# Layer 0's one-hot blocks go through DRAM to layer 3, which loads them where VectorE built them

## The chip, the cores and the metric

The kernel is written for Trainium2 and runs on one NeuronCore. The metric is the device time of one execution in microseconds. Times shown with no other unit are microseconds.

## What is computed

Four layers of message passing on one graph of 6250 nodes and 100000 edges, each layer added to the node features and normalised:

```python
edge_index = jnp.stack([src, dst])
x = _layernorm(x + _L0_gnn_ref(x, edge_attr_16, edge_attr_4, ..., edge_index), axis=-1)
x = _layernorm(x + _L1_gnn_ref(x, edge_attr_3, edge_attr_64, ..., edge_index), axis=-1)
x = _layernorm(x + _L2_gnn_ref(x, node_vec1, edge_attr_16, edge_attr_4, src, dst, ...), axis=-1)
x = _layernorm(x + _L3_gnn_ref(x, node_vec1, src, dst, edge_attr_4, edge_attr_64, ...), axis=-1)
```

Layer 3 in short (layers 1 and 2 have the same shape; layer 0 adds an attention over the edges of a node):

```python
hid = jax.nn.silu(edge_scalars @ fc_w1 * _inv(R))
w = hid @ fc_w2 * _inv(FC_HID)
w1, w2, w3, w4, w5 = jnp.split(w, [64, 128, 160, 192], axis=-1)
es, ev = h_s[edge_src], h_v[edge_src]
m_s1 = w1 * es * e0
m_s2 = w4 * jnp.einsum('eci,ei->ec', ev, e1) * _inv(3)
m_v1 = (w2 * es)[:, :, None] * e1[:, None, :]
m_v2 = w3[:, :, None] * ev * e0[:, :, None]
m_v3 = w5[:, :, None] * jnp.cross(ev, e1[:, None, :]) * _inv(2)
agg_s = jax.ops.segment_sum(mid_s, edge_dst, num_segments=n) * inv_nn
agg_v = jax.ops.segment_sum(mid_v, edge_dst, num_segments=n) * inv_nn
```

Layers 0, 2 and 3 sum over the edges by destination, layer 1 by source.

## The kernel before

A first stage sorts the edges twice, by blocks of 128 destination nodes and of 128 source nodes, and writes one record per edge to DRAM: `rec_dst` in destination order, `rec_src` (written during layer 0) in source order. Each block's edges are padded to full pairs of 128-edge groups (`G` = 2), so that a pair belongs to one block. There are 440 pairs (`NP`), and every edge loop runs over them in order, four to an iteration of a hardware loop (`QP` = 110 iterations; `i` is the iteration, `u` the pair in it). A pair is called a step here. All tiles of a step have 128 partitions, one edge each, times two groups.

The sum over a block's edges is a matmul with a one-hot block: `oh[:, u]`, 128 edges x 2 groups x 128 nodes of float32, holds 1 where the edge's place in the block (the first word of a record in destination order) is the node's. Layers 0, 2 and 3 use the same records in the same order, so that their one-hot blocks are equal; `oh` has four slots.

**Layer 0** (`layer0_edges`) is a pipeline of five stages: at each step the engines work on stage a of pair u, b of u-1, c of u-2, d of u-3 and e of u-4. VectorE builds the one-hot block in stage a (`one_hot`, line 2047, one instruction for each group, from SBUF), TensorE turns it (line 1809), ScalarE makes a mask of it in stage b (line 1724) and TensorE sums with it in stage e (line 1792). SyncE's queue loads a pair's records (line 875) and edge features (line 876) as soon as the pair four before has passed stage c (waits at 1598 and 1600, on VectorE's line 1970 and ScalarE's line 848). After every second pair, in the first 98 of 110 iterations, it also copies rows for the second sort (lines 1608, 1610, 1611), which GpSimd scatters by indirect DMA (line 1634). GpSimd gathers the source rows (line 1647) and does part of the products on its own (lines 836 to 839).

**Layers 1, 2 and 3** share `edge_loop`. A step is:
- SyncE: records (line 875) and features (line 876), four slots; it waits for the product of the pair four before (line 925) and ScalarE's part of it (line 927).
- GpSimd: two indirect gathers of 128 source rows (line 949) into `shared`, after the records have landed.
- TensorE: the features of the pair three ahead are transposed (line 1014) and go through the first layer (1018), the weights of the pair two ahead are made (1024), and this pair's block sums are two matmuls with `oh` (1032), written between the former.
- ScalarE: copies features (962), activates (967), scales the weights (973, layers 2 and 3) and multiplies by the axes (983).
- VectorE (`product`): lines 1079 to 1108, the compare at line 1094 among them, with `keep` (1119) adding the sums of the pair three before to the block's row in SBUF.

Between the edge loops `node_pass` does the work per node; its stores of skip rows are at line 1492.

Of the kernel before, what the change touches and what calls it, by code (L numbers as in the profile page):

```python
# [11 lines left out]
P = 128  # L12
G = 2
# [52 lines left out]
def build(nc, ins, out, N, E, CH):  # L66
# [8 lines left out]
    with ctx:  # L75
# [39 lines left out]
        QP = NP // 4  # L115
# [3 lines left out]
        tables = [nc.dram_tensor(f"table{n}", (NB * P, 224 if n in (1, 3) else F), fp32).ap() for n in range(4)]  # L119
        skips = [nc.dram_tensor(f"skip{n}", (NB * P, 192), fp32).ap() for n in range(4)]  # L120
        rec_dst_v = rec_dst.rearrange("(i u p g) r -> i u p g r", u=4, g=G, p=P)
        rec_src_v = rec_src.rearrange("(i u p g) r -> i u p g r", u=4, g=G, p=P)
# [756 lines left out]
        def edge_loop(L):  # L879
# [20 lines left out]
            products = [tp[:, 0], tp[:, 1], gat.rearrange("p u g f -> p (u g f)")[:, 0:G * TPW].rearrange(  # L900
                "p (g f) -> p g f", g=G), shared[:, 3136:3136 + G * TPW].rearrange("p (g f) -> p g f", g=G)]
            pE, pH, ramp = BK[0][:, 0:128], BK[0][:, 128:256], BK[1][:, 0:P]
            pW, pS = [BK[2], BK[3]], BK[4:8]
# [12 lines left out]
            with nc.Block() as block:  # L916
                @block.sync
                def _(sp):
                    start(sp)

                    def records(i, u, first=False):
# [6 lines left out]
                        load_records(sp, L, i, u, rec_in[u].h)  # L928

                    for u in range(4):  # L930
                        records(0, u, True)
                    with sp.Fori(1, QP) as i:
                        for u in range(4):
                            records(i, u)

                @block.gpsimd
# [71 lines left out]
                def _(pe):  # L1008
# [18 lines left out]
                    def sums(i, u, g):  # L1027
                        if g == 0:
                            pe.wait_ge(tp_ready.h, tp_ready.done(i, u))
                            pe.wait_ge(axes_done.h, axes_done.done(i, u))  # L1030
                            pe.wait_ge(kept.h, kept.free(i, u, 4))
                        done = nc.tensor.matmul(pS[u][:, 0:TW], oh[:, u, g, :], products[u][:, g, 64:64 + TW],  # L1032
                                                start=g == 0, stop=g == G - 1)
                        if g == G - 1:
                            done.then_inc(summed.h, 1)
# [23 lines left out]
                def _(ve):  # L1059
# [7 lines left out]
                    def product(i, u, ahead):  # L1067
# [21 lines left out]
                        else:  # L1089
# [3 lines left out]
                        done.then_inc(vy_ready.h, 1)  # L1093
                        nc.vector.tensor_tensor(oh[:, u], ramp.unsqueeze(1).to_broadcast([P, G, P]),
                                                rec[:, u, :, L.key:L.key + 1].to_broadcast([P, G, P]), ALU.is_equal)
                        ve.wait_ge(vy_ready.h, vy_ready.done(i, u))
# [410 lines left out]
        def layer0_edges(L):  # L1507
# [3 lines left out]


            rec_in = [mark(f"rec_in{u}", 32 * QP) for u in range(4)]
            gat_in = [mark(f"gat_in{u}", 32 * QP) for u in range(4)]
# [74 lines left out]
            with nc.Block() as block:  # L1589
                @block.sync  # L1590
                def _(sp):
# [11 lines left out]
                    def src_rows(i, h, first=False):  # L1603
# [7 lines left out]
                        sp.dma_start(srow[:, h, :, 68:74], held).then_inc(src_rows_in[h], 16)  # L1611

                    for u in range(4):
                        records(0, u, True)
                        if u % 2:
                            src_rows(0, u // 2, True)
                    with sp.Fori(1, SQ) as i:
                        for u in range(4):
                            records(i, u)
                            if u % 2:  # L1620
                                src_rows(i, u // 2)
                    with sp.Fori(SQ, QP) as i:
                        for u in range(4):
                            records(i, u)

                @block.gpsimd
# [241 lines left out]
                def _(ve):  # L1868
# [172 lines left out]
                    def one_hot(i, u):  # L2041
                        s4 = u % 4
                        ve.wait_ge(rec_in[s4].h, rec_in[s4].at(i * 32 + 32))

                        ve.wait_ge(summed.h, summed.free(i, u, 4))
                        for g in range(G):
                            last = nc.vector.tensor_scalar(oh[:, s4, g, :], iota1[:, :], rec[:, s4, g, 0:1], None,
# [146 lines left out]
```

## Time and profile before

| | us |
|---|---|
| median of 3 runs | 11576.72 |
| lowest and highest | 11572.08, 11643.26 |
| profiled execution, its own time | 11571.02 |
| its span, first to last instruction | 11569.1 |

The profile is of one execution. A row's busy time counts the instructions of an engine, not its waits; TensorE's matmuls overlap and their ends are modelled. Edge loops run from about 1760 to 6070 us (layer 0), 6090 to 7690 (layer 1), 7990 to 9620 (layer 2) and 9780 to 11390 (layer 3).

### The profile page before, as it was taken

What the parts mean: (1) busy time and instruction counts of PE and PEld (TensorE: products, weight loads), DVE (VectorE), ACT (ScalarE), POOL (GpSimd) and SP (SyncE); (2) the same over time, 40 slices, a digit from 0 to 9 for tenths busy, and PEclk for the clock granted to TensorE, in tenths of its full rate; (3) what the DMA queues carried; (4) which work ended last, traced back from release to release, by engine and by line L of the source; (5) the groups of instructions that cost most, each with busy time, mean ns of one, the idle gap of its engine ahead of it and who ended that gap; (6) DMA issues with size and microseconds to landing.
All of it is one profiled execution on the core that took longest, in us unless ns stands there. A gap on an engine that the chain in (4) does not pass through costs nothing. (4 is left out here: it accounts for less than half of the span.)

```text
span 11569.1 us, 247299 instructions
## 1 busy us (share of the span) xinstructions
PE 9345.7 (81%) x47028; PEld 6396.0 (55%) x47029; DVE 8792.8 (76%) x31963; ACT 6940.0 (60%) x26312; POOL 6489.8 (56%) x9546
## 2 busy tenths in 40 slices
PE   5246318999999999999988888887888888888887
PEld 2123217888888888888874444455333335444445
DVE  5168308999999999999978988864555556888885
ACT  0000117888888888888865555544666666666664
POOL 4630567777777777777535555532554553555551
PEclk7579559999999999999989999976998999999996
DMA  6310221111111111111123333331222223333333
GB/s 234 100 48 0 85 77 35 36 36 37 36 36 36 37 36 36 36 36 34 20 44 85 85 85 82 81 60 39 51 51 50 53 51 68 85 81 85 84 85 58
DMA packets 1597878, 692.02 MB, mean 60 GB/s; under 512 B 1378318, under 2 KB 1469386, under 8 KB 1597642
## 3 DMA queue, kind: packets, MB, share of 16 engines
q0 software_dynamic: 219136, 411.56, 14.3%
q1 hardware_dynamic: 1365416, 274.29, 12.8%
q10 hardware_dynamic: 13218, 4.99, 0.2%
q8 instruction: 37, 0.61, 0.0%
q14 instruction: 71, 0.58, 0.0%
HBM read 515.04 MB, written 171.77 MB: 59 GB/s over the span
## 5 line engine op out<-in xcount | busy, mean ns | idle before, releaser
L949 POOL DMA_INDIRECT shared<-table,rec x2640 | 2560.1, 970 | 2324.6 <-issue 1047.2
L1024 PE MATMUL bank<-w_fc,hT 128*128 128x448 f32 x2640 | 1314.4, 581 | 203.7 <-ACT hT L967 118.7
L1032 PE MATMUL bank<-tp,oh 128*128 128x480 f32 (+1 forms) x2640 | 1344.8, 593 | 117.7 <-issue 62.0
L817 POOL DMA_INDIRECT rec_dst<-ACC x784 | 771.4, 984 | 957.9 <-issue 846.6
L983 ACT ACTIVATE tp<-tp,rec 128x64 f32<-128x64 f32 x3960 | 1016.7, 336 | 191.5 <-DVE tp L1079 103.5
L1018 PEld LDWEIGHTS bank<-efT,w_fc 128*128 128x128 f32 (+1 forms) x2640 | 464.6, 195 | 1085.6 <-ACT efT L962 640.2
L1683 ACT ACTIVATE shared<-bank 128x512 f32<-128x512 f32 x1760 | 943.3, 586 | 123.1 <-PE bank L1758 82.3
L1647 POOL DMA_INDIRECT gat<-table,rec x880 | 892.6, 1014 | 220.2 <-issue 199.3
L1634 POOL DMA_INDIRECT rec_src<-ACC x784 | 843.5, 1076 | 196.7 <-issue 188.5
L967 ACT ACTIVATE hT<-bank 128x128 f32<-128x128 f32 x1320 | 366.5, 278 | 976.8 <-PE bank L1018 446.7
L1024 PEld LDWEIGHTS bank<-w_fc,hT 128*128 128x128 f32 x2640 | 510.8, 200 | 787.0 <-issue 572.9
L1758 PE MATMUL bank<-ident,tp 128*128 128x128 f32 x7040 | 935.9, 276 | 3.3 <-ACT tp L848 2.0
L1018 PE MATMUL bank<-efT,w_fc 128*128 128x128 f32 (+1 forms) x2640 | 594.0, 307 | 353.2 <-ACT efT L962 290.9
L1758 PEld LDWEIGHTS bank<-ident,tp 128*128 128x128 f32 x7040 | 832.4, 147 | 3.9 <-ACT tp L848 2.3
L1119 DVE TENSOR_TENSOR ACC<-ACC,bank 128x480 f32 (+1 forms) x1320 | 811.5, 615 | 3.2 <-PE bank L1032 1.6
L1079 DVE TENSOR_TENSOR tp<-bank,shared 128x256 f32<-128x256 f32 x660 | 279.5, 423 | 589.6 <-ACT bank L973 301.5
L1086 DVE TENSOR_TENSOR shared<-shared,rec 128x288 f32<-128x288 f32 x1760 | 720.5, 451 | 0.0
L1767 PE MATMUL bank<-w_vvlin,shared 128*128 128x32 f32 x5280 | 712.5, 272 | 0.0
L962 ACT ACTIVATE efT<-bank 128x128 f32<-128x128 f32 (+1 forms) x1320 | 355.4, 269 | 582.6 <-remote 299.3
L551 PE MATMUL bank<-ACC 128*128 128x350 f32 x448 | 245.8, 639 | 554.1 <-issue 326.2
L1032 PE MATMUL bank<-shared,oh 128*128 128x480 f32 (+1 forms) x1320 | 651.9, 577 | 43.7 <-issue 23.3
L1032 PE MATMUL bank<-gat,oh 128*128 128x480 f32 (+1 forms) x1320 | 656.4, 580 | 35.6 <-issue 17.4
(272 smaller groups left out, 25733.5 us busy)
## 6 DMA issues: line engine op xcount, KB each, us to landing
shared<-table,rec POOLq DMA_INDIRECT x2640
rec_dst<-tp SPq DMA_DIRECT2D x44, 900.0 KB, 24.3
ACC<-in_attrs SPq DMA_DIRECT2D x56, 637.0 KB
rec_src<-tp SPq DMA_DIRECT2D x44, 730.0 KB
efr<-rec_src SPq DMA_DIRECT2D x440, 64.0 KB
efr<-rec_dst SPq DMA_DIRECT2D x440, 64.0 KB
ACC<-in_attrs SPq DMA_DIRECT2D x196, 130.0 KB
rec<-rec_dst SPq DMA_DIRECT2D x1320, 10.0 KB
```

What stands on the lines that cost most here:

```text
L817: nc.gpsimd.indirect_dma_start(out=rec_dst[:, :], out_offset=IOff(ap=pos_of[0][:, t:t + 1], axis=0), in_=stage[:, u, c, 0:RD], in_offset=None,
L949: nc.gpsimd.indirect_dma_start(out=gatx[:, u, g, 0:L.row], out_offset=None, in_=tables[L.n][:, :], in_offset=IOff(ap=rec[:, u, g, L.idx:L. ...
L983: done = nc.scalar.activation(t[:, g, lo:lo + 64], t[:, g, 0:64], ACT.Copy, scale=rec[:, u, g, L.y + k:L.y + k + 1])
L1018: nc.tensor.matmul(pH, fc1[0:EW, :], efT[0:EW, u % 2, :], start=True, stop=True)\
L1024: nc.tensor.matmul(pW[u % 2][:, 0:448], hT[:, u % 2, :], fc2[:, :], start=True, stop=True)\
L1032: done = nc.tensor.matmul(pS[u][:, 0:TW], oh[:, u, g, :], products[u][:, g, 64:64 + TW], start=g == 0, stop=g == G - 1)
L1086: done = nc.vector.tensor_tensor(vy[:, g], ranges(row[:, g, 64:65], [[32, 3], [32, 3], [1, 32]]), ranges(rec[:, u, g, L.y:L.y + 1], [[2, 3 ...
L1119: nc.vector.tensor_tensor(row, row, pS[u][:, 0:TW], ALU.add).then_inc(kept.h, 1)
L1634: nc.gpsimd.indirect_dma_start(out=rec_src[:, :], out_offset=IOff(ap=srow_i[:, h, c, RS:RS + 1], axis=0), in_=srow[:, h, c, 0:RS], in_offs ...
L1647: nc.gpsimd.indirect_dma_start(out=gat[:, s4, g, :], out_offset=None, in_=tables[0][:, :], in_offset=IOff(ap=rec[:, s4, g, 1:2].bitcast(i3 ...
L1683: nc.scalar.activation(into[:, g, :], pT[g][:, :], ACT.Copy).then_inc(copied_.h, 1)
L1758: last = nc.tensor.transpose(pT[g][:, 128 * k:128 * k + 128], tp[:, slot, g, lo:lo + 128], ident[:, :])
```

## The change

The one-hot blocks of layer 0 are stored to a new DRAM tensor, `hots`, of 440 blocks of 128 KB. In layer 0 SyncE stores block (i-1, u) right behind the record loads of (i, u), and VectorE waits for that slot's store before it overwrites the slot. At the end of the layer SyncE waits for all stores. In layer 3 VectorE's compare is left out; SyncE loads the block of the pair before behind each pair's record loads, after the block sums that last read the slot, and TensorE waits for the load ahead of its sums. Layers 1 and 2 stay as they are.

```diff
+        hots = nc.dram_tensor("hots", (NP * P, G * P), fp32).ap()
+        hots_v = hots.rearrange("(i u p) f -> i u p f", u=4, p=P)
...
+            stored_hots = L.n == 3
+            hot_in = [sem(f"hot_in{u}") for u in range(4)] if stored_hots else None
...
+                    def hot(i, u, first=False):
+                        if not first:
+                            sp.wait_ge(summed.h, summed.free(i, u, 4))
+                            sp.sem_inc(sp_tick, 1)
+                        sp.dma_start(oh[:, u].rearrange("p g e -> p (g e)"), hots_v[i, u]).then_inc(hot_in[u], 16)
+
                     for u in range(4):
                         records(0, u, True)
+                        if stored_hots and u:
+                            hot(0, u - 1, True)
                     with sp.Fori(1, QP) as i:
                         for u in range(4):
                             records(i, u)
+                            if stored_hots:
+                                hot(*((i, u - 1) if u else (i - 1, 3)))
+                    if stored_hots:
+                        hot(QP - 1, 3)
...
                     def sums(i, u, g):
                         if g == 0:
+                            if stored_hots:
+                                pe.wait_ge(hot_in[u], i * 16 + 16)
...
-                        nc.vector.tensor_tensor(oh[:, u], ramp.unsqueeze(1).to_broadcast([P, G, P]),
-                                                rec[:, u, :, L.key:L.key + 1].to_broadcast([P, G, P]), ALU.is_equal)
+                        if not stored_hots:
+                            nc.vector.tensor_tensor(oh[:, u], ramp.unsqueeze(1).to_broadcast([P, G, P]),
+                                                    rec[:, u, :, L.key:L.key + 1].to_broadcast([P, G, P]),
+                                                    ALU.is_equal)
...
+                    def hot_out(i, u):
+                        sp.wait_ge(oh_ready.h, oh_ready.done(i, u))
+                        sp.dma_start(hots_v[i, u], oh[:, u].rearrange("p g e -> p (g e)"))\
+                            .then_inc(hot_stored[u], 16)
...
                     with sp.Fori(1, SQ) as i:
                         for u in range(4):
                             records(i, u)
+                            hot_out(i - 1, u)
                             if u % 2:
                                 src_rows(i, u // 2)
                     with sp.Fori(SQ, QP) as i:
                         for u in range(4):
                             records(i, u)
+                            hot_out(i - 1, u)
+                    for u in range(4):
+                        hot_out(QP - 1, u)
+                    for u in range(4):
+                        sp.wait_ge(hot_stored[u], 16 * QP)
...
                         ve.wait_ge(summed.h, summed.free(i, u, 4))
+                        if not isinstance(i, int) or i:
+                            ve.wait_ge(hot_stored[s4], i * 16)
                         for g in range(G):
```

## Rows read from the trace of the kernel before

**Rows 1.** The page, busy time and share of the span of each engine.

```profile
PE 9345.7 (81%) x47028; PEld 6396.0 (55%) x47029; DVE 8792.8 (76%) x31963; ACT 6940.0 (60%) x26312; POOL 6489.8 (56%) x9546
```

**Rows 2.** Line 1094 in layer 3: durations in ns, first and last start.

```profile
L1094 DVE TENSOR_TENSOR oh<-bank,rec x440: 407/418/430, 9783.0 to 11381.4; 128x256 f32<-128x256 f32 x147
```

**Rows 3.** Windows in layers 0, 1, 2, 3: busy, clock, DMA share, GB/s.

```profile
2900.00:3900.00 1000.00, 946.42 (x7273) 844.27 (x7271) 938.09 (x4006) 839.66 (x3058) 766.57 (x1479) 0.99 0.20 36
6150.00:7500.00 1350.00, 1147.61 (x3344) 561.17 (x3343) 1194.76 (x3711) 745.20 (x2969) 724.30 (x743) 0.95 0.38 84
8200.00:9600.00 1400.00, 1174.57 (x3388) 546.60 (x3389) 813.77 (x2635) 903.41 (x3765) 715.59 (x752) 0.92 0.29 51
10000.00:11000.00 1000.00, 844.18 (x2464) 411.21 (x2463) 881.47 (x2736) 679.24 (x2740) 536.81 (x547) 0.97 0.37 83
```

**Rows 4.** Groups by line, windows of layers 3 (first five), 1, 2: busy, mean | idle.

```profile
L1094 DVE TENSOR_TENSOR oh<-bank,rec 128x256 f32<-128x256 f32 x274 | 114.4, 417 | 0.0
L1079 DVE TENSOR_TENSOR tp<-bank,shared 128x256 f32<-128x256 f32 x136 | 57.5, 423 | 64.8 <-ACT bank L973 45.8 <-issue 14.4 <-DMA shared<-table,rec 3.6
L1079 DVE TENSOR_TENSOR gat<-bank,shared 128x256 f32<-128x256 f32 x69 | 29.0, 420 | 30.6 <-ACT bank L973 22.0 <-issue 4.6 <-DMA shared<-table,rec 4.0
L1079 DVE TENSOR_TENSOR shared<-bank,shared 128x256 f32<-128x256 f32 x68 | 28.6, 421 | 23.1 <-ACT bank L973 17.8 <-issue 3.8 <-DMA shared<-table,rec 1.2
L949 POOL DMA_INDIRECT shared<-table,rec x547 | 536.8, 981 | 464.3 <-DMA efr<-rec_dst 216.9 <-issue 213.2 <-DVE tp L1108 15.8
...
L1094 DVE TENSOR_TENSOR oh<-bank,rec 128x256 f32<-128x256 f32 x371 | 154.9, 417 | 0.0
...
L1094 DVE TENSOR_TENSOR oh<-bank,rec 128x256 f32<-128x256 f32 x376 | 157.2, 418 | 0.0
```

**Rows 5.** Timeline of four steps in layer 3: start, duration, instruction.

```profile
10501.31 0.42 DVE L1079 TENSOR_TENSOR gat<-bank,shared 128x256 f32<-128x256 f32 x1
10501.69 0.54 SPq L875 DMA_DIRECT2D rec<-rec_dst  x1
10502.42 0.54 SPq L876 DMA_DIRECT2D efr<-rec_dst  x1
...
10503.29 0.97 PE L1032 MATMUL bank<-tp,oh 128*128 128x480 f32 x2
...
10504.22 0.34 DVE L1108 TENSOR_TENSOR gat<-shared,bank 128x192 f32<-128x192 f32 x1
10504.48 0.42 DVE L1079 TENSOR_TENSOR shared<-bank,shared 128x256 f32<-128x256 f32 x1
...
10505.42 0.02 SPq L875 DMA_DIRECT2D rec<-rec_dst  x1
10505.47 0.99 POOL L949 DMA_INDIRECT shared<-table,rec  x1 [0.85 <-issue]
...
10507.14 0.02 SPq L876 DMA_DIRECT2D efr<-rec_dst  x1
...
10511.83 0.23 SPq L875 DMA_DIRECT2D rec<-rec_dst  x1
...
10513.33 0.01 SPq L876 DMA_DIRECT2D efr<-rec_dst  x1
```

**Rows 6.** Timeline of a disturbed step in layer 3.

```profile
10530.20 0.82 SPq L875 DMA_DIRECT2D rec<-rec_dst  x1
10530.81 0.95 POOL L949 DMA_INDIRECT shared<-table,rec  x1 [0.30 <-issue]
10531.78 0.81 SPq L876 DMA_DIRECT2D efr<-rec_dst  x1
10532.69 0.28 ACT L962 ACTIVATE efT<-bank 128x128 f32<-128x128 f32 x1 [2.27 <-remote]
10533.44 0.42 DVE L1079 TENSOR_TENSOR shared<-bank,shared 128x256 f32<-128x256 f32 x1 [1.76 <-ACT bank L973]
```

**Rows 7.** SyncE's waits: layer 3 (three largest), layer 0: us, times, longest.

```profile
SPq L925 <- DVE tp L1108: 54.8, 39, 3.7
SPq L925 <- DVE gat L1108: 37.6, 23, 2.5
SPq L925 <- DVE shared L1108: 31.8, 20, 3.2
...
SPq L1598 <- DVE tp L1970: 534.6, 106, 6.9
SPq L1600 <- ACT tp L848: 3.0, 2, 1.6
```

**Rows 8.** Line 876 in layer 3's window: ns, least, middle, most.

```profile
L876 SPq MOVE efr<-rec_dst x274: 4/29/892, 10001.2 to 10999.6; - x137
```

**Rows 9.** Timeline of SyncE in the node pass after layer 0.

```profile
6002.27 0.43 SPq L1492 DMA_DIRECT2D skip<-gat  x1
6002.75 0.43 SPq L1487 DMA_DIRECT2D table<-vsv  x1
```

**Rows 10.** Timeline of layer 0, one slot's release to its next use.

```profile
3414.48 0.21 DVE L1970 TENSOR_TENSOR tp<-t_sum,t_dot 128x64 f32<-128x64 f32 x1
3416.64 0.45 SPq L875 DMA_DIRECT2D rec<-rec_dst  x1
3417.27 0.54 SPq L876 DMA_DIRECT2D efr<-rec_dst  x1
...
3418.72 0.69 SPq L1610 DMA_DIRECT2D ACC<-ACC  x1
3419.19 1.02 POOL L1647 DMA_INDIRECT gat<-table,rec  x1 [0.15 <-issue]
3419.46 0.68 SPq L1611 DMA_DIRECT2D ACC<-ACC  x1
...
3428.13 0.48 DVE L2047 TENSOR_SCALAR oh<-iota,rec 128x128 f32<-128x128 f32 x2
```

**Rows 11.** DMA issues of the span: KB each, median us to landing.

```profile
skip<-gat SPq DMA_DIRECT2D x98, 96.0 KB, 1.7
```

**Rows 12.** GpSimd's waits in layer 0's window: us, times, longest.

```profile
POOL t_cr L836 <- DVE vsv L2003: 51.0, 49, 2.0
POOL t_cr L836 <- issue: 47.2, 67, 1.0
POOL t_cr L836 <- DVE msg L1976: 30.9, 26, 1.2
```

More of the change, by code:

```diff
@@ L1507, in layer0_edges @@
         def layer0_edges(L):
+            hot_stored = [sem(f"hot_stored{u}") for u in range(4)]
             rec_in = [mark(f"rec_in{u}", 32 * QP) for u in range(4)]
```

## Prediction

> **What bounds the kernel now.** I read the page's shares first, then one window of each edge loop, then the idle time ahead of the group the change removes, then SyncE's queue. Over the span TensorE is busy 81% and VectorE 76% [rows 1]: too mixed to price an edit in one layer, so the stages decide.
>
> The compare that goes is line 1094 in layer 3: 440 instructions, 418 ns in the middle, started from 9783.0 to 11381.4 us [rows 2]. 1598.4 / 439 = 3.64 us is a step there. The windows [rows 3] give the work of one step when divided by the steps in them, which are the counts of line 1094 [rows 4]:
> - layer 3 (274 steps in 1000 us): 3.65 us a step, VectorE 3.22, TensorE 3.08, ScalarE 2.48, GpSimd 1.96;
> - layer 1 (371 in 1350): 3.64 a step, VectorE 3.22, TensorE 3.09;
> - layer 2 (376 in 1400): 3.72 a step, VectorE 2.16, TensorE 3.12 at a granted clock of 0.92, ScalarE 2.40.
>
> What the reader is to see: layer 2 has a third less VectorE work than layer 3 and takes a little longer. VectorE is the longest engine of layer 3, but 0.43 us of each step is not its work. That idle time stands almost all ahead of line 1079, the first operation of a step (64.8 + 30.6 + 23.1 = 118.5 us in 274 steps, most of it put down to ScalarE's scaling, line 973) [rows 4]. An undisturbed step is 3.17 us (10501.31 to 10504.48) [rows 5]. In a disturbed one line 1079 waits 1.76 us for line 973; that followed line 962, which stood 2.27 us while SyncE's two issues were 1.58 us apart and GpSimd's gather ran over them [rows 6]. GpSimd's gathers wait 216.9 us of the 1000 for the record loads [rows 4].
>
> So the loop is held by two things in turn: VectorE when the supply is on time, and the supply (SyncE issues two loads, GpSimd two gathers a step) when it isn't. SyncE is not idle in between: it waited for compute in only some 128 us of the 1000 in layer 3 (54.8 + 37.6 + 31.8, and under 4 of others), against 538 us in layer 0 [rows 7]. Alone, its issues follow each other at 0.73 us (10501.69, 10502.42); beside a gather at 1.50 to 1.72 (10505.42 to 10507.14, 10511.83 to 10513.33) [rows 5]. The register move ahead of the feature load stretches up to 892 ns in layer 3, from a median of 29 [rows 8].
>
> **Layer 3, what goes.** 440 × 0.417 = 184 us of VectorE. In the window VectorE drops from 3.22 to 2.80 us a step and TensorE, 3.08, becomes the longest. If the 0.43 of stall stayed as it is, a step would be 3.08 + 0.43 = 3.51, a gain of 0.14 × 440 = 60 us. 184 us is the upper bound, if TensorE's busy time (modelled ends) hides slack.
>
> **Layer 3, what the stall does.** It does not stay. A shorter step leaves the four buffers less time: records of a step are issued when the step four before has been multiplied, so issue, landing, gather and landing of the gather must fit in three steps, and TensorE transposes the features already in the following step. Layer 2 is the nearest row: same two issues, same two gathers a step, longest engine 3.12, and a stall of 3.72 - 3.12 = 0.60. Put on layer 3's new longest engine: 3.08 + 0.60 = 3.68, which is +0.03 × 440 = +13 us. The relief is swallowed.
>
> **Layer 3, what is added.** A third issue on SyncE in every step, 440 in all: 128 rows of 1 KB, placed after the records of the following buffer and behind a wait for the block sums. The trace has no such load. Nearest are the skip stores, 128 rows of 768 B issued while nothing gathers: the next issue follows after 0.48 us (6002.27 to 6002.75) [rows 9]; far end the stretched 1.72 [rows 5]. Two issues now take 1.46 to 3.2 us of SyncE a step, three take 1.9 to 4.9 out of 3.65. What is queued behind the new wait and issue is the next step's record loads, and behind those the gathers and the feature transposes. The sums waited for are normally done by then (line 1032 of one step ends at 10504.26, as the next product does at 10504.56) [rows 5], so the wait itself I cost at nothing; if TensorE is late, it adds its lateness to the next records. The load's own landing is covered: it is issued some three steps, 11 us, ahead of the sums that read it. TensorE's extra wait stands ahead of one it makes anyway. The 128 KB a step raise 83 GB/s to about 119 at a DMA share of 0.37 [rows 3]; there is room.
>
> The cost of the third issue is then extra stall. Lower end nothing (nobody waits for this load, SyncE has idle gaps); a gain is excluded, as a queue with one more entry issues nothing earlier. Upper end: stall in proportion to the issues, 0.60 × 3/2 = 0.90, step 3.98, +0.33 × 440 = +145 us. I take the middle, stall 0.75, since the issue can collide like the others but only delays what follows it: step 3.83, which is +0.18 × 440 = +80 us for the layer.
>
> The trace has 1.50 to 1.72 us from one issue to the next beside a gather [rows 5], no small part of a 3.65 us step. On this the Trainium skill (DMA: Bandwidth & Descriptors, Issuing engines are not separate DMA queues) says that what a sequencer spends on starting a DMA is usually small beside the DMA itself; by that rule the third issue would be free and the first rival below would hold (-60 to -184 us in place of +80).
>
> **Layer 0.** Nothing is removed there, so a gain is excluded. 440 stores are added behind the record loads. SyncE waits 538 us of 1000 [rows 7], so the issue is covered. The store of a block is issued after line 876, e.g. at 3417.8 (release 3414.7 by line 1970, then ScalarE, then two loads), and the compare that reuses the slot is nearly a step and a half on, about 3428 [rows 10]: 10 us for a store, where a 96 KB one lands in 1.7 [rows 11]. VectorE's new wait is thus passed at once; behind it would stand all of VectorE's step. The store goes ahead of the source rows (lines 1608 to 1611), which go out 0.5 to 1.5 us later and which GpSimd's scatters need; GpSimd then waits, but it idles about 1.2 us a step ahead of line 836 (51.0 + 47.2 + 30.9 us in 106 steps) [rows 12], which takes it up. TensorE is busy 946 of 1000 us there [rows 3], so what isn't hidden shows in full: 0 to 0.2 us a step, 0 to 88 us. I take 10. The drain of the last stores costs about one landing, 2 us.
>
> **The sum.** The profiled execution took 11571.0 us (span 11569.1), 5.7 under the median 11576.7. 11571 + 80 + 10 + 2 = 11663; put on the median, 11669. I say 11670.
>
> **Rivals.**
> - VectorE's time comes back (the supply keeps up, the new load finds gaps): -60 to -184 us in layer 3, 11395 to 11520; with the middle, 11455. For it: VectorE is the longest engine and an undisturbed step is VectorE from end to end [rows 5]. Against: layer 2. Chance 0.18, half of it beyond 1%.
> - Supply-bound and nothing added: layer 3 within ±0.1 us a step, 11530 to 11620, middle 11590. For: layer 2's 3.72 [rows 3]. Against: SyncE's short waits [rows 7]. Chance 0.25.
> - Slower, SyncE becomes the bound of layer 3: three issues back to back beside gathers. It decides from the point where three issues exceed the step, 3.65 / 3 = 1.22 us an issue; at the 1.50 of a stretched one a step is 4.5, +0.85 × 440 = +374, in all about 11950. For: the stretched issues. Against: SyncE still waits for compute in 82 of 274 steps (39 + 23 + 20) [rows 7], and gathers spread out along with the step, which frees SyncE. Chance 0.14.
> - Layer 0 pays (+88 on top of layer 3's +80, 11745): the store collides with the gather pair of line 1647. Against: lines 1610 and 1611 already do and keep 0.7 us apart [rows 10]. Chance 0.05.
>
> **How the numbers follow.** The forecast (layer 3 +13 to +145, layer 0 0 to 30: 11590 to 11755) has 0.38. A measurement of this kernel can hardly tell less than 1%, 116 us, from no change. Faster by over 1%: half of the first rival, 0.09. Slower by over 1%: the part of the forecast above 11693, 62 of its 165 us, with the last two rivals, 0.14 + 0.14 + 0.05 = 0.33. Same: the rest, 0.58. For 8 in 10 I leave out the lower part of the first rival (0.09) and most of the third (0.11): 11480 to 11880.
>
> **What would show it.** Right: in layer 3 line 1094 is gone, VectorE at about 2.8 us a step, yet a step of 3.7 to 3.9; more idle time ahead of line 1079's successor; SyncE's waits for line 1108's successor shrink below 128 us in 1000; a lower granted clock there. In layer 0 the step stays at 9.4 us. Wrong: a layer 3 step at or under 3.5 (the first rival), a step over 4.2 with SyncE never waiting (the third), or a layer 0 step over 9.5. The forecast fails most easily at the stall: 0.60 is carried over from a layer with another TensorE clock, and 3/2 is a proportion, not a measurement.

## The result, and the profile after

The changed kernel takes 11728.98 us (median of 10 runs, 11695.44 to 11745.22), the kernel before in the same series 11591.25 (10 runs, 11552.28 to 11643.26). The ratio is 1.0114, 95% interval 1.0095 to 1.0134: 1.1% slower, by the ratio some 132 us (the medians differ by 138). The forecast was 11670 on a median of 11577, 0.8% slower. The profiled execution after took 11727.43 us, with a span of 11725.5. The experiments below were timed in several series, on more than one chip, and the median of the kernel before differs between series by up to 1% (11480 to 11591); so each is compared by its ratio to the kernel before in its own series.

First the page's line of busy times, to be held against [rows 1]. VectorE has lost 85 us in all, less than half of the 184 us that line 1094 of layer 3 was worth by its durations.

```profile
PE 9424.4 (80%) x47028; PEld 6403.3 (55%) x47029; DVE 8707.4 (74%) x31523; ACT 6937.4 (59%) x26312; POOL 6498.8 (55%) x9546
```

Where the time is: the first operation of a step, which was line 1079, is line 1097 after. Its starts in layer 3 (durations in ns, then first and last start) run from 9826.9 to 11536.6 us, where [rows 2] had 1598.4 us from first to last: 1709.7 / 439 = 3.89 us a step for 3.64, 111 us more. The two profiled executions differ by 156 us in all; most of the rest lies in layers 1 and 2 (24 and 13 us), whose code is unchanged, so a step read from one execution is good to some hundredths of a us.

```profile
L1097 DVE TENSOR_TENSOR tp<-bank,shared x220: 416/425/427, 9826.9 to 11529.8; 128x256 f32<-128x256 f32 x110
...
L1097 DVE TENSOR_TENSOR shared<-bank,shared x110: 416/425/427, 9836.9 to 11536.6; 128x256 f32<-128x256 f32 x110
```

The windows of layers 0 and 3 (as in [rows 3]: busy time and instructions of TensorE, its weight loads, VectorE, ScalarE and GpSimd, then the granted clock, the DMA share and GB/s; layer 3's window lies 50 us later, since the layer starts later). Layer 0 moves 50 GB/s for 36 and is otherwise as it was. Layer 3 moves 112 for 83 at a DMA share of 0.46. VectorE now has 9 instructions a step there, so 2307 of them are 256.3 steps, 3.90 us each, VectorE 3.01, TensorE 3.13, at the same granted clock of 0.97.

```profile
2900.00:3900.00 1000.00, 949.71 (x7275) 847.68 (x7274) 939.44 (x4009) 839.23 (x3061) 771.29 (x1477) 0.99 0.24 50
...
10050.00:11050.00 1000.00, 802.31 (x2307) 369.78 (x2306) 771.63 (x2307) 634.78 (x2564) 500.71 (x514) 0.97 0.46 112
```

The groups of layer 3's window that answer to [rows 4]. The idle time ahead of a step's first operation is 109.8 + 59.1 + 51.1 = 220 us in 256 steps, 0.86 us a step where it was 0.43. Besides ScalarE's scaling it is now the gathered rows that come late (49.4, 22.2 and 22.6 us). TensorE's transpose waits 64.1 us for features; the last line is the kernel before, where it waited 2.2 us for them in the same 1000.

```profile
L965 POOL DMA_INDIRECT shared<-table,rec x514 | 501.9, 976 | 500.1 <-issue 189.2 <-DMA efr<-rec_dst 134.1 <-DVE gat L1128 72.7
L1030 PE MATMUL bank<-ident,efr 128*128 128x128 f32 x256 | 78.0, 305 | 75.4 <-DMA efr<-rec_dst 64.1 <-issue 10.3
L1097 DVE TENSOR_TENSOR tp<-bank,shared 128x256 f32<-128x256 f32 x129 | 54.7, 424 | 109.8 <-DMA shared<-table,rec 49.4 <-ACT bank L989 43.1 <-issue 9.4
L1097 DVE TENSOR_TENSOR gat<-bank,shared 128x256 f32<-128x256 f32 x64 | 27.1, 424 | 59.1 <-ACT bank L989 31.3 <-DMA shared<-table,rec 22.2 <-issue 3.0
L1097 DVE TENSOR_TENSOR shared<-bank,shared 128x256 f32<-128x256 f32 x64 | 27.1, 424 | 51.1 <-ACT bank L989 23.2 <-DMA shared<-table,rec 22.6 <-issue 5.3
...
PE bank L1014 <- DMA efr<-rec_dst: 2.2, 5, 0.6
```

The decisive view is SyncE's waits in the same 1000 us of layer 3 (total, times, longest). These two rows are the whole answer: 7.3 us, where [rows 7] had some 128. The new wait for the sums (line 937) is not among them. SyncE hardly waits for another engine in layer 3 any more.

```profile
SPq L929 <- DVE tp L1128: 4.8, 2, 3.1
SPq L929 <- DVE shared L1128: 2.5, 4, 0.8
```

How that looks in SyncE's timeline after, over three rounds of a step (lines 877 and 878 load records and features, 938 the blocks): they take 3.26, 2.57 and, from 10513.05 on, 7.66 us, in which SyncE waits for nothing that the trace names. In the long round GpSimd starts five gathers, one close behind the other (10512.98 to 10518.27). In [rows 5] a round had two loads.

```profile
10507.22 0.53 SPq L877 DMA_DIRECT2D rec<-rec_dst  x1
...
10510.48 0.01 SPq L877 DMA_DIRECT2D rec<-rec_dst  x1
10510.63 0.54 SPq L878 DMA_DIRECT2D efr<-rec_dst  x1
10511.42 0.39 SPq L938 DMA_DIRECT2D oh<-hots  x1
10513.05 0.01 SPq L877 DMA_DIRECT2D rec<-rec_dst  x1
10514.63 0.02 SPq L878 DMA_DIRECT2D efr<-rec_dst  x1
10517.59 0.71 SPq L938 DMA_DIRECT2D oh<-hots  x1
10520.71 0.56 SPq L877 DMA_DIRECT2D rec<-rec_dst  x1
```

### The profile page after: what moved, and what is told of

Its sections match the earlier page's. It is cut to its first block and busy times, and to the rows that moved or that the text cites. A ratio compares the mean times of both kernels' runs of the same rounds, so it can differ in the third digit from the quotient of the medians.

```text
span 11725.5 us, 250692 instructions
## 1 busy us (share of the span) xinstructions
PE 9424.4 (80%) x47028; PEld 6403.3 (55%) x47029; DVE 8707.4 (74%) x31523; ACT 6937.4 (59%) x26312; POOL 6498.8 (55%) x9546
## 5 line engine op out<-in xcount | busy, mean ns | idle before, releaser
L1715 ACT ACTIVATE shared<-bank 128x512 f32<-128x512 f32 x1760 | 944.9, 586 | 128.7 <-PE bank L1790 96.5
L1813 PEld LDWEIGHTS bank<-w_val,shared 128*128 128x128 f32 x5280 | 681.6, 192 | 0.0
```

Of the source, the lines that this page charges most:

```text
L1715: nc.scalar.activation(into[:, g, :], pT[g][:, :], ACT.Copy).then_inc(copied_.h, 1)
```

## The experiments

The theories: A, SyncE's third load of a step is what costs; B, its 128 KB are in the way of other transfers; C, SyncE's new wait for the sums holds back the loads behind it; D, taking the compare away is itself what lengthens the step; R1 and R4 are the first and the last rival of the prediction. E and F are about what sets the step of the kernel before, G and H about what makes a load of SyncE dear.

Twelve kernels, each timed against the kernel before. "Step" is layer 3's, in the profiled execution, by the windows 10050 to 11050 us: 1000 divided by VectorE's count over its instructions a step (10 with the compare, 9 without; load_beside 10). "SyncE waits" is the sum of its waits in that window. "Per load" is the rest of the window, by steps and loads: what SyncE spent on one load, its registers, waits that are already met and stretched instructions included. It is an average, worked out from the step: where SyncE never waits it is the step over the loads, so it can't by itself show that SyncE sets the step; the waits and the edits do that.

| kernel | ratio to before, 95% | step us | loads a step | SyncE waits us | per load us |
|---|---|---|---|---|---|
| before | 1 | 3.65 | 2 | 128.7 | 1.59 |
| changed | 1.0114 (1.0095 to 1.0134) | 3.90 | 3 | 7.3 | 1.29 |
| no_compare | 1.0000 (0.9984 to 1.0016) | 3.65 | 2 | 137.6 | 1.57 |
| load_beside | 1.0126 (1.0103 to 1.0149) | 4.04 | 3 | 7.1 | 1.34 |
| stores_only | 1.0016 (1.0004 to 1.0028) | 3.65 | 2 | 132.9 | 1.58 |
| one_row | 1.0113 (1.0095 to 1.0131) | 3.98 | 3 | 19.4 | 1.30 |
| hot_later | 1.0116 (1.0075 to 1.0156) | 4.00 | 3 | 8.9 | 1.32 |
| hot_pairs | 1.0084 (1.0056 to 1.0112) | 3.82 | 2.5 | 47.4 | 1.46 |
| act_queue | 1.0020 (1.0002 to 1.0038) | 3.68 | 2 | 72.3 | 1.71 |
| features_early | 1.0146 (1.0110 to 1.0182) | 3.77 | 2 | 49.6 | 1.79 |
| half_gather | 0.9811 (0.9775 to 0.9847) | 3.05 | 3 | 198.3 | 0.82 |
| half_gather_before | 0.9891 (0.9868 to 0.9914) | 3.26 | 2 | 473.2 | 0.86 |
| records_alone | 0.9958 (0.9944 to 0.9972) | 3.53 | 2 | 124.6 | 1.54 |
| records_alone_act | 1.0003 (0.9984 to 1.0022) | 3.61 | 2 | 129.0 | 1.57 |

**no_compare: VectorE's relief alone.** On the kernel before:

```diff
-                        nc.vector.tensor_tensor(oh[:, u], ramp..., rec[..., L.key...]..., ALU.is_equal)
+                        if L.n != 3:
+                            nc.vector.tensor_tensor(oh[:, u], ramp..., rec[..., L.key...]..., ALU.is_equal)
```

> The kernel before with one edit: in layer 3 VectorE leaves the one-hot compare out, and TensorE sums with the blocks that layer 2 left behind, so layer 3's sums are of other data. No store, no load is added. It tells what VectorE's relief is worth by itself. Theory A (the forecast's: TensorE's 3.08 us a step and a stall beside it set layer 3, the relief is swallowed): layer 3 stays at 3.60 to 3.68 us a step, 11575 to 11610 us against 11591 for the kernel before. Rival R1 (VectorE's time comes back): 3.2 to 3.5 us a step, 11400 to 11530 us. By the trace of after a step of VectorE is 3.04 us busy where it was 3.21, so of the 0.42 us compare only some 0.17 us can come back even if VectorE were the bound, 75 us.

Measured: no change (1.0000). Layer 3's window, in the columns of [rows 3]:

```profile
10050.00:11050.00 1000.00, 853.44 (x2468) 409.61 (x2468) 819.74 (x2469) 673.38 (x2744) 534.84 (x549) 0.97 0.39 84
```

2469 / 9 = 274.3 steps, as before, and VectorE 2.99 us a step where it was 3.22. Two things follow: the relief is worth nothing in this kernel, and it is 0.23 us a step rather than the compare's own 0.42. Most of the rest of the compare had lain beside its neighbours; with it gone, the others take as long as they did (the longest group 449 ns each, 451 before).

**load_beside: the third load alone.** On the changed kernel, with the compare kept:

```diff
-                        sp.dma_start(oh[:, u].rearrange("p g e -> p (g e)"), hots_v[i, u]).then_inc(hot_in[u], 16)
+                        aside = (msg if u < 2 else vsv).rearrange("p u g f -> p (u g f)")
+                        sp.dma_start(aside[:, 256 * (u % 2):256 * (u % 2) + 256], hots_v[i, u]).then_inc(hot_in[u], 16)
...
-                            if stored_hots:
-                                pe.wait_ge(hot_in[u], i * 16 + 16)
```

> The changed kernel, but layer 3 compares on VectorE as before, and the stored blocks are loaded by SyncE into a buffer that nobody reads (TensorE doesn't wait for them). It tells what the third load of a step costs with VectorE's work unchanged. Theory A (three issues of SyncE at 1.30 us each set the step, nothing else): 3.85 to 3.95 us a step, 11700 to 11740 us, as the changed kernel. Theory B (the 128 KB of a step slow the other transfers): about the same. Theory D (taking the compare away is what lengthens the step, by changing who waits for whom): the step stays 3.60 to 3.70, 11590 to 11620 us.

Measured: 1.0126, the whole loss and by its middle a little more; its step, 4.04 us, lies over the 3.95 that A gave at most, as do those of one_row and hot_later below (3.98 and 4.00). The load costs this much though nobody waits for it; D is out.

**stores_only: what layer 0 pays.** On the changed kernel:

```diff
-            stored_hots = L.n == 3
+            stored_hots = False
```

> The changed kernel with layer 0's stores, but layer 3 as before: it compares, and loads no block. It tells what layer 0 pays. The forecast's term: +10 us for layer 0 and +2 us for the drain, 11595 to 11610 us against 11591. Rival R4 (VectorE waits for the stores): +88 us, about 11680 us. By the trace of after layer 0 is 5 us longer: 11595 us.

Measured: 1.0016, which is 5 to 32 us by its interval. Layer 0 itself, by the starts of its first one-hot, took 4151.3 us before (1756.7 to 5908.0), 4154.2 here and 4156.5 in the changed kernel:

```profile
L2081 DVE TENSOR_SCALAR oh<-iota,rec x880: 271/281/483, 1751.7 to 5905.9; 128x128 f32<-128x128 f32 x176
```

So R4's 88 us are out.

**one_row: the bytes.** On the changed kernel:

```diff
-                        sp.dma_start(oh[:, u].rearrange("p g e -> p (g e)"), hots_v[i, u]).then_inc(hot_in[u], 16)
+                        sp.dma_start(oh[0:1, u].rearrange("p g e -> p (g e)"), hots_v[i, u, 0:1]).then_inc(hot_in[u], 16)
```

> The changed kernel, but each load of layer 3 takes one row of 1 KB instead of 128 (127 partitions keep layer 2's blocks, so layer 3's sums are of other data). The number of loads is the same, their bytes are a 128th. Theory A (what an issue costs SyncE, whatever it moves): 3.8 to 3.95 us a step, 11690 to 11740 us. Theory B (the bytes): the step falls to 3.64 us or under, 11600 us or less.

Measured: 1.0113, the changed kernel's own loss, with a 128th of the third load's bytes. Layer 3's window has a DMA share of 0.36 and 77 GB/s, under those of before (0.37, 83), and the step is no shorter:

```profile
10050.00:11050.00 1000.00, 807.86 (x2262) 378.61 (x2263) 756.34 (x2263) 619.87 (x2514) 492.46 (x503) 0.94 0.36 77
```

B is out: it isn't the transfer.

**hot_later: the new wait.** On the changed kernel (the first and last rounds are shifted alike):

```diff
-                                hot(*((i, u - 1) if u else (i - 1, 3)))
+                                hot(*((i, u - 2) if u > 1 else (i - 1, u + 2)))
```

> The changed kernel, but in SyncE's order each load of blocks stands one step later, so that the sums it waits for are a step further back. Theory A (three issues of SyncE a step, back to back): no change, 3.85 to 3.95 us a step in layer 3, 11700 to 11740 us. Theory C (SyncE's new wait for the sums holds back the records behind it): the step falls towards 3.64 us, 11600 to 11640 us. After's trace has only a few us of 1000 on that wait, which speaks against C.

Measured: 1.0116. C is out: it isn't the time that SyncE waits for the sums. The instructions of that wait are still there.

**hot_pairs: fewer loads, the same bytes.** On the changed kernel (a pair of blocks after every second step's records):

```diff
-                        sp.dma_start(oh[:, u].rearrange("p g e -> p (g e)"), hots_v[i, u]).then_inc(hot_in[u], 16)
+                        sp.dma_start(oh[:, u:u + 2].rearrange("p u g e -> p u (g e)"),
+                                     hots_v[i, u:u + 2].rearrange("u p f -> p u f")).then_inc(hot_in[u], 16)
```

> The changed kernel, but one load brings the blocks of two steps, so SyncE issues 2.5 loads a step and moves the same bytes. Theory A with 1.30 us for an issue: 3.25 us of issues a step, less than the step of before, so layer 3 falls back to 3.64 to 3.72 us, 11595 to 11645 us. If an issue's price goes with its bytes or rows instead: 3.85 to 3.95 us, 11700 us and over; one_row has spoken against that.

Measured: 1.0084, a step of 3.82 us. The direction is A's, the amount isn't: half of the added loads removed gave back about a quarter of the loss (the two intervals overlap). SyncE waits again (47.4 us), but a load came to 1.46 us in place of 1.29. So SyncE's time doesn't go in proportion to its loads; the average rises as they get fewer, also in the next two.

**act_queue: the loads on another queue.** On the changed kernel, in ScalarE's step (SyncE's own loads of blocks are left out):

```diff
+                    def hot(i, u, first=False):
+                        if not first:
+                            ac.wait_ge(summed.h, summed.free(i, u, 4))
+                        ac.dma_start(oh[:, u].rearrange("p g e -> p (g e)"), hots_v[i, u]).then_inc(hot_in[u], 16)
...
                         axes(i, u)
+                        if stored_hots and (not end or last(u, 2)):
+                            hot(*after(i, u, 2))
```

> The changed kernel, but ScalarE issues the loads of blocks on its own queue, two steps ahead of their use. SyncE then has two issues a step as in the kernel before. Theory A: the price is SyncE's, so the step falls back to 3.60 to 3.70 us, 11590 to 11630 us, if ScalarE (2.5 us busy in a step of 3.9) has room for the issue; if an issue takes ScalarE 1.3 us as it takes SyncE, ScalarE comes to 3.75 us a step and the time to some 11650 us. Theory B (transfers in each other's way): 3.85 to 3.95 us, 11700 us and over.

Measured: 1.0020, inside A's range; of the changed kernel's 1.1% nearly all is gone, and what is left is about what stores_only has. The bytes are all there (118 GB/s at a DMA share of 0.49, more than the changed kernel's 112 and 0.46):

```profile
10050.00:11050.00 1000.00, 850.42 (x2444) 412.12 (x2444) 814.11 (x2443) 668.76 (x2715) 529.92 (x544) 0.95 0.49 118
```

It is SyncE's place that was short, not the transfers'. The Trainium skill (Perfetto Trace Analysis, DMA Optimizations) says that where descriptor generation is the bottleneck (the issuing engine looks busy with slices, as opposed to actual DMA time), balancing the DMAs across the engines that can issue them may help. The remedy agrees with these two runs (1.0114 to 1.0020); whether descriptor generation is what fills SyncE's time, no run shows. But the best that it reaches is the time before, as no_compare says it must.

**features_early: another order of SyncE's loads.** On the kernel before, in layers 1 to 3 (features have semaphores of their own):

```diff
+                    def features(i, u, first=False):
+                        if not first:
+                            sp.wait_ge(ef_t.h, ef_t.free(i, u, 4))
+                            sp.sem_inc(sp_tick, 1)
+                        sp.dma_start(efr[:, u, 0:G * L.efw]..., L.records[i, u, ...]).then_inc(ef_in[u].h, 16)
...
                             records(i, u)
+                            features(*after(i, u, 2))
```

> The kernel before with another edit, in layers 1 to 3: features are loaded two steps earlier, into a slot that TensorE has long turned, and have semaphores of their own, so that the gather waits for the records alone and not for the features issued behind them. Loads and bytes are the same. It tells what sets the 3.64 us step, which no_compare left standing. Theory E (the way round from a slot's last use over SyncE's two issues, the landing of the features and the gather sets the step; GpSimd waits 0.79 us a step for the features): 3.3 to 3.5 us a step in layers 1 to 3, 200 to 400 us less. Theory F (TensorE's 3.08 us and its own stall set it): 3.60 to 3.70 us, 11560 to 11600 us.

Measured: 1.0146, slower, which neither theory had. Loads and bytes are as before; what is new for SyncE is one more wait, nearly always met (2.9 us of the 1000 are spent on it), with its registers and its count. SyncE's waits fell from 128.7 to 49.6 us and a load came to 1.79 us. That SyncE's extra instructions alone did this is the likeliest reading, since records_alone below has the same semaphores without them and is faster; but the order of the loads changed too, and no run parts the two.

**half_gather: what stretches SyncE.** On the changed kernel:

```diff
-                        for g in range(G):
+                        for g in range(1 if L.n == 3 else G):
                             nc.gpsimd.indirect_dma_start(
...
-                        ve.wait_ge(gat_in[u].h, gat_in[u].at(i * 32 + 32))
+                        gi = 16 if L.n == 3 else 32
+                        ve.wait_ge(gat_in[u].h, gat_in[u].at(i * gi + gi))
```

> The changed kernel, but in layer 3 GpSimd gathers the rows of only one of a step's two edges (the other edge's rows stay those of layer 2, so layer 3's sums are of other data). SyncE's three loads a step stay. It tells whether it is the gathers that stretch SyncE's work. Theory G (a load of SyncE is dear because GpSimd's gathers run beside it): SyncE gets long waits again, the step falls to 3.1 to 3.6 us, 11380 to 11600 us. Theory H (three loads cost SyncE 3.9 us a step whatever runs beside them): 3.85 to 3.95 us, 11690 to 11740 us.

Measured: 0.9811, a step of 3.05 us, just under G's range, with all three loads in it. Layer 3's window and SyncE's waits:

```profile
10050.00:11050.00 1000.00, 969.82 (x2951) 490.34 (x2950) 968.17 (x2951) 808.46 (x3278) 321.06 (x329) 1.00 0.47 106
```

```profile
SPq L929 <- DVE tp L1129: 101.3, 162, 1.1
SPq L929 <- DVE gat L1129: 53.3, 81, 0.7
SPq L929 <- DVE shared L1129: 43.7, 82, 1.4
```

TensorE and VectorE are both busy 97% of the time, and SyncE, which could not keep up with three loads in 3.9 us, waits 198 us of 1000 with three loads in 3.05. A load comes to 0.82 us. The DMA share (0.47 for 0.46) and the GB/s (106 for 112) are as in the changed kernel, so it is not the traffic. The same shows in single instructions of SyncE, here the register instructions ahead of the features' load (least, middle, most ns). In the changed kernel:

```profile
L878 SPq FUSED_REGOPS  x257: 4/37/845, 10050.1 to 11048.7; - x129
L878 SPq MOVE efr<-rec_dst x257: 4/29/853, 10050.2 to 11048.8; - x129
```

In half_gather:

```profile
L878 SPq FUSED_REGOPS  x328: 37/37/43, 10052.2 to 11050.0; - x164
L878 SPq MOVE efr<-rec_dst x327: 29/29/29, 10052.3 to 11046.8; - x164
L938 SPq MOVE oh<-hots x328: 5/46/415, 10050.5 to 11047.6; - x164
```

Ahead of the features' load an instruction that only moves a register took up to 853 ns in the changed kernel, as in [rows 8], and 29 each time with half the gathers. Ahead of the blocks' load it still took up to 415 ns (last line), so not every stretch is gone. G holds: what makes SyncE slow is GpSimd's gathers, here the second one of a step.

**half_gather_before: the same edit on the kernel before.** It tells what the change would be worth where the gathers don't stand in the way.

> half_gather's edit on the kernel before: in layer 3 GpSimd gathers the rows of one of a step's two edges (the other edge's rows stay those of layer 2), VectorE compares, SyncE has two loads a step. half_gather, the same with the blocks loaded instead of compared, took 3.05 us a step and 0.981 of the time before. Theory G2 (with the gathers out of the way VectorE, 3.21 us busy a step, is the bound, and the change's relief would come back): 3.2 to 3.35 us a step, 0.986 to 0.992 of the time before. Rival (VectorE's relief is worth nothing here either, TensorE sets both): 3.05 to 3.10 us, 0.979 to 0.983.

Measured: 0.9891, a step of 3.26 us with VectorE busy 98% of it:

```profile
10050.00:11050.00 1000.00, 907.82 (x2763) 459.17 (x2763) 981.77 (x3071) 766.84 (x3070) 320.30 (x307) 1.00 0.29 59
...
L876 SPq MOVE efr<-rec_dst x307: 29/29/29, 10050.7 to 11047.7; - x154
```

Here VectorE is the bound, and the change takes the step from 3.26 to 3.05 us and the ratio from 0.9891 to 0.9811. So the relief is real, some 0.2 us a step or 90 us, and with two gathers a step the kernel before couldn't use it (no_compare).

The four kernels with and without the third load, and with one gather or two, tell what each adds to SyncE's own time in a step (the per-load figure times the loads). The third load adds 3.87 - 3.18 = 0.69 us with two gathers and 2.45 - 1.72 = 0.73 with one. The second gather adds 3.87 - 2.45 = 1.42 with three loads and 3.18 - 1.72 = 1.46 with two. So here a load had a price of some 0.7 us, close to the 0.73 of an issue alone [rows 5], beside a toll of some 1.4 us a step for the second gather. The kernel before had 128.7 / 274 = 0.47 us of SyncE's waits a step to give; 0.69 - 0.47 = 0.22 us a step, times 440 an estimate of some 100 us, against the 111 measured. hot_pairs, act_queue and features_early lie 0.1 to 0.4 us over these sums (3.64, 3.42 and 3.58 us of SyncE a step), so they are no full account.

**records_alone and records_alone_act: shortening the supply.** On the kernel before, in layers 1 to 3: the gather no longer waits for the features that are issued behind the records.

```diff
-                        load_records(sp, L, i, u, rec_in[u].h)
+                        lo, w = L.head
+                        sp.dma_start(rec[:, u, :, 0:w], L.records[i, u, :, :, lo:lo + w]).then_inc(rec_in[u].h, 16)
+                        sp.dma_start(efr[:, u, 0:G * L.efw]..., L.records[i, u, ...]).then_inc(ef_in[u].h, 16)
...
-                        po.wait_ge(rec_in[u].h, rec_in[u].at(i * 32 + 32))
+                        po.wait_ge(rec_in[u].h, rec_in[u].at(i * 16 + 16))
```

> The kernel before with another edit, in layers 1 to 3: the records have semaphores of their own, so that the gather waits for them and not for the features issued behind them; features go to TensorE alone. SyncE's instructions, their order, the loads and the bytes are as before (features_early had one more wait of SyncE in a step). Theory E (the way round a slot over SyncE, the landing of the features and the gather sets the step): 3.3 to 3.55 us a step in layers 1 to 3, 11180 to 11450 us. Theory F (not this way round): 3.60 to 3.70 us, 11570 to 11600 us.

Measured: 0.9958, 0.4% faster than the kernel before and the fastest of the kernels that leave nothing out. Layer 3's step is 3.53 us, layer 1's 1558.9 / 439 = 3.55 by the starts of its first and last step. These steps lie at the upper end of E's, but the time doesn't reach it: against the profiled execution of the kernel before, layers 1 and 3 gain 40 and 49 us and layer 2 nothing (3.73 us a step for 3.71). Part of this may be the series, in which the kernel before had a median of 11511; by the ratio the whole gain is some 48 us. GpSimd's waits in layer 3's window show why it is so little. Waiting for features is gone (218.6 us in the kernel before), and most of it has turned into waiting for the records themselves:

```profile
POOL shared L953 <- issue: 180.2, 444, 2.2
POOL shared L953 <- DMA rec<-rec_dst: 145.9, 53, 4.7
POOL shared L953 <- DVE tp L1113: 68.0, 41, 2.9
```

> records_alone and act_queue together: no compare in layer 3, ScalarE issues the loads of blocks, the gather waits for the records alone. If the gather's start sets the step, VectorE's relief may count here, where it was worth nothing in no_compare: up to 0.2 us a step less than records_alone in layer 3, 80 us. If not: as records_alone, or 20 to 40 us over it for ScalarE's issues.

Measured: 1.0003, some 50 us over records_alone, where the expectation had 20 to 40 for ScalarE's issues if VectorE's relief doesn't count; layer 0's stores (18 us in stores_only) may be the rest. So with the gather's start a little earlier VectorE's relief is still worth nothing.

## Why the prediction came out as it did, step by step

- **That the relief would be swallowed** was right, and no_compare shows it without any load: 1.0000. The reason given, by analogy with layer 2, was that the supply and not VectorE's work holds the step; half_gather_before bears it out (with one gather a step VectorE is 98% busy and the step is 3.26). That the stall of layer 2, 0.60, would be the right size was not tested.
- **The size of the relief** was wrong by a factor of two. I took the compare's 0.417 us off VectorE's 3.22 and had 2.80; VectorE came to 2.99 (no_compare) and 3.01 (after). The durations of rows overlap, so a removed instruction gives back only what did not lie under its neighbours. The upper bound of the first rival was thus some 0.2 us a step, 90 us, not 184, and half_gather shows that this much comes back when nothing else is in the way.
- **What bounds layer 3 after** is the step that failed. The forecast had TensorE's 3.08 us and a stall of 0.75 beside it. That comes to 3.83, near the measured 3.90, and what stands beside TensorE's 3.13 now is 0.77; but 0.75 was the middle between nothing and a proportion of 3/2, so that nearness is luck. That the loads behind the new one come later, and with them the gathers and the transposes, was foreseen and is in the trace. What failed is that SyncE was taken to have gaps for the issue, which then only delays now and then: its waits fell to 7.3 us of 1000, and its own work is the step. This is the third rival's mechanism, to which I had given 11950 us and 0.14. Its price was wrong: 1.50 for each issue put the gathers' toll into every load, where a third load added 0.69. The argument against it, that SyncE still waited for compute in 82 of 274 steps, was true and not enough: those waits were 0.47 us a step.
- **The price of the third load**: +80 us by the middle of 0 and 145; in the profiled executions +111, and load_beside puts the loss on the load alone. With the load in other forms layer 3 took all of the upper end's 3.98 or more: 3.98 to 4.04 us a step in one_row, hot_later and load_beside. That it would not be the bytes, for which the prediction saw room, holds by one_row and act_queue; that the new wait costs nothing holds by hot_later and by line 937's absence from SyncE's waits.
- **What a start costs.** The third load added some 0.7 us to SyncE's step, its register and semaphore instructions included, and one_row shows the start with these instructions, and only 1 KB behind it, costing the whole 1.1%. The Trainium skill (DMA: Bandwidth & Descriptors, Issuing engines are not separate DMA queues) says that a sequencer's time to start a transfer is usually small beside the transfer; by it the third load would have been free, and the measurement decides against that here.
- **Layer 0** was given +10 and the drain +2; the profiled execution has +5, stores_only +18 us (5 to 32). VectorE's new wait for the stores does not appear among its waits there. SyncE's waits fell from 537.6 us of 1000 [rows 7] to the 502.8 of these two lines: the cover of the stores was there and was used.

```profile
SPq L1619 <- DVE tp L2002: 462.9, 106, 6.7
SPq L1621 <- ACT tp L850: 39.9, 27, 1.7
```

- **The signs.** The step (3.90), the idle time ahead of line 1097 (0.86 us), SyncE's shrunken waits and layer 0's step (4156.5 / 439 = 9.47) came as said. VectorE's 2.8 us did not (3.01), nor did the lower clock: the granted clock of layer 3 stayed at 0.97 (in one_row and half_gather it was 0.94 and 1.00). Of the third rival's sign one half came, SyncE that no longer waits, without the step over 4.2.
- **What can be told from no change.** The prediction held that less than 1% could hardly be told, and gave "same" 0.58 and slower by over 1% 0.33. The measured 1.1% falls to the latter, and ten runs of each kernel told it to within 0.2%.

Open: how a gather of GpSimd slows SyncE's instructions. half_gather halves the gathers' number together with GpSimd's time (500.71 to 321.06 us busy in 1000), the rows read and the starts, and no run takes these apart. Nor is the third load parted from the wait and the register instructions that come with it on SyncE: every run that has the one has the other, and features_early, which adds a wait and no load, lost 1.5%. Nor does a run show what sets the step of the kernel before, beyond that neither VectorE's relief (no_compare) nor an earlier start of the gathers (records_alone) moves it by more than some 0.1 us.

## What to carry to other kernels

Before giving an idle-looking DMA queue one more transfer a step, add up its waits in that stage: 128 us in 274 steps were 0.47 us a step, too little for a load that added 0.7. Take that price from a difference between two kernels, or from issues that nothing disturbs in the same stage (0.73), not from the average of a disturbed one (1.59 before), which holds costs that don't grow with the loads, nor from another stage (0.48). Check that the relieved engine sets the step by leaving its work out altogether, before building the machinery that replaces it; and where a queue must carry more, try another engine's queue first.

## What was not expected of the hardware

SyncE's own instructions stretch where GpSimd runs two gathers a step: the register move ahead of the features' load takes up to 853 ns in layer 3 of the changed kernel (892 in the kernel before [rows 8]), with a median of 29. With one gather a step it took 29 ns each time, in both kernels. A second gather a step took some 1.4 us of SyncE's time, more than the load that was added, whether SyncE had two loads or three. So the time per load fell as loads were added (1.59 us with two a step, 1.29 with three): the load did not get cheaper, the gathers' toll was spread over more of them.
